# Merging the key and value transfers of a two-block kernel and moving its side jobs to other engines and steps

**Profiler page.** How to read it: one execution, slowest core, us unless ns; L and a number is a source line. 1 busy time by engine, 2 the same in 40 slices (tenths; PEclk the granted TensorE clock), 3 DMA queues, 4 the chain that set the end, 5 groups by cost and what they waited for, 6 DMA issues and landing times.

```text
span 462.3 us, 7936 instructions
## 1 busy us (share of the span) xinstructions
PE 411.7 (89%) x2208; PEld 291.2 (63%) x2208; DVE 355.4 (77%) x923; ACT 318.5 (69%) x930; POOL 253.8 (55%) x277
## 2 busy tenths in 40 slices
PE   8978879899699889988679896897999999999995
PEld 6666757687587667655345444554567777788783
DVE  5768786877998869888948795598856798879763
ACT  4466559788678667776759696798984575686452
POOL 3303257888776777722534364444437874666663
PEclk9999998999999999999979897999999999999998
DMA  6830024374033144350332442621315343433640
GB/s 182 265 115 2 0 94 136 137 283 156 22 112 95 31 151 127 113 153 25 91 89 63 127 134 73 140 70 47 81 46 170 119 137 97 131 118 98 190 124 23
DMA packets 48170, 50.47 MB, mean 109 GB/s; under 512 B 6644, under 2 KB 34876, under 8 KB 48128
## 3 DMA queue, kind: packets, MB, share of 16 engines
q1 hardware_dynamic: 48128, 49.98, 36.0%
HBM read 43.00 MB, written 6.96 MB: 108 GB/s over the span
## 4 chain that ended last, share of the span: by engine, by line
PE 17%; POOL 11%; issue 7%; DVE 7%; ACT 7%; SPq 4%; DMA 3%; POOLq 0%; DVEq 0%
POOL hidl L512 10%; ACT EX L1240 5%; PE P L1590 4%; PE P L1607 4%; SPq L362 3%; DVE nm L955 3%; PE P L1597 3%; PE P L1316 2%; PE P L1318 1%; PE P L1317 1%; DMA attention_rows<-O 1%; PE P L1458 1%; DMA KS<-kv_parts 1%; DVE tmp L1024 1%; DMA kv_parts<-kvs 1%
## 5 line engine op out<-in xcount | busy, mean ns | idle before, releaser
L512 POOL TENSOR_TENSOR hidl<-tmp,hidh 128x512 fp32r<-128x512 f32 x116 | 149.3, 1298 | 66.0 <-ACT hidh L1181 60.7
L1240 ACT ACTIVATE EX<-P 128x256 f32<-128x256 f32 x256 | 95.5, 400 | 29.6 <-PE P L1597 29.3
L1181 ACT ACTIVATE hidh<-tmp 128x512 fp32r<-128x512 f32 (+1 forms) x116 | 73.3, 632 | 59.8 <-DVE tmp L920 29.1
L955 DVE TENSOR_REDUCE nm<-P 128x2 fp32r<-128x512 f32 x128 | 82.8, 680 | 29.3 <-PE P L1590 28.2
L1316 PE MATMUL P<-XH,WH 128*128 128x512 f32 x172 | 74.7, 434 | 4.9 <-DVE tmp L920 3.1
L556 POOL TENSOR_TENSOR qs<-qT,rz 128x128 f32<-128x128 f32 x64 | 25.7, 423 | 82.1 <-DVE rz L963 82.1
L1590 PE MATMUL P<-VS,KS 128*128 128x512 f32 x128 | 60.2, 470 | 10.1 <-DMA KS<-kv_parts 8.4
L1318 PE MATMUL P<-XL,WH 128*128 128x512 f32 x172 | 68.3, 397 | 0.0
L1317 PE MATMUL P<-XH,WL 128*128 128x512 f32 x172 | 67.9, 395 | 0.0
L920 DVE TENSOR_TENSOR tmp<-P,G 128x512 f32<-128x512 f32 x64 | 43.3, 685 | 19.6 <-issue 9.7
L1240 ACT ACTIVATION_READ_ACCUMULATOR EX<-P 128x1 f32 x256 | 57.4, 224 | 0.0
(11 more groups left out here) (144 smaller groups left out, 721.2 us busy)
## 6 DMA issues: line engine op xcount, KB each, us to landing
G<-gate_rows SPq DMA_DIRECT2D x56, 256.0 KB, 3.6
VS<-zero_rows SPq DMA_DIRECT2D x8, 512.0 KB, 5.3
kv_parts<-kvs SPq DMA_DIRECT2D x16, 256.0 KB, 2.9
VS<-kv_parts SPq DMA_DIRECT2D x96, 32.0 KB
KS<-kv_parts SPq DMA_DIRECT2D x96, 32.0 KB
G<-gate_rows SPq DMA_DIRECT2D x8, 224.0 KB, 3.0
G<-gate_rows SPq DMA_DIRECT2D x8, 192.0 KB, 3.3
G<-gate_rows SPq DMA_DIRECT2D x8, 160.0 KB, 3.4
```

The lines of the kernel that those rows point to most:

```text
L512: nc.gpsimd.tensor_tensor(hidl[:, u % 4, :], source, hidh[:, u % 4, :].bitcast(fp32), ALU.subtract).then_inc(s["low_ready"], 1)
L955: v.tensor_reduce(nm1[:, k // UPG % 4, k % UPG, :], P[:, bank_s1(k), :].rearrange("p (j s) -> p j s", j=2), AX.X, ALU.max, negate=True).th ...
L1181: sc.activation(hidh[k, u % 4, :], source[k], ACT.Copy).then_inc(s["high_ready"], 1)
L1240: last = sc.activation(ex1(g, j)[:, h * S:(h + 1) * S], P[:, bank_s1(k), n * S:(n + 1) * S], ACT.Exp, accum_out=Z1[:, g % 4, j, h:h + 1])
```

**Old kernel.**

| what | before |
| --- | --- |
| time, median of three | 467.43 us (466.91 to 468.55) |
| the profiled execution's own time | 464.08 us |
| its span | 462.3 us |
| busy over the span: TensorE, VectorE, ScalarE, Pool | 411.7, 355.4, 318.5, 253.8 us |
| 260 to 280 us: TensorE, VectorE, ScalarE busy, granted clock | 19.77, 18.72, 18.44 us, 1.00 |
| 220 to 240 us: the same | 13.05, 12.60, 11.39 us, 0.83 |
| 280 to 300 us: the same | 14.64, 10.39, 13.38 us, 0.83 |
| context copies on ScalarE (O<-P), 32 of 388 ns | 12.4 us |
| one zero store of 512 KB, issue to landing | 3.0 us |

**Computes.**

```python
x = x + ga * L0_attn(layernorm(x) * (1 + ca) + sa)       # one head, 128 wide
x = x + gb * L0_ffn(layernorm(x) * (1 + cb) + sb)        # 8 experts, top 2, one shared
x = x + ga1 * L1_attn(layernorm(x) * (1 + ca1) + sa1)
x = x + gb1 * L1_ffn(layernorm(x) * (1 + cb1) + sb1)     # 8 experts, top 2, one shared

def L1_attn(x, Wq, bq, Wk, bk, Wv, bv, temperature):     # h = 16 heads, dh = 8
    q = (x @ Wq + bq).reshape(b, h, dh, t)               # a plain reshape, no transpose
    k = (x @ Wk + bk).reshape(b, h, dh, t)
    v = (x @ Wv + bv).reshape(b, h, dh, t)
    attn = softmax(einsum('bhdt,bhds->bhts', k, v) * temperature, axis=-1)
    return einsum('bhdt,bhts->bhds', q, attn).reshape(b, t, d)
```

**Modification.** Three things change together. The parts of keys and values lie in memory as two arrays of rows with four slots (high, high or low, and so on, and a slot of zeros), so that one batch is read with five transfers instead of 24; a tile is written with six instead of one, and the zero slots are written once in the opening. The VectorE copies of the context sums replace ScalarE's. Pool splits keys and values and applies the layer norm in the loop, and many side jobs sit at other steps.

```diff
-        N_CLEAR = 2 * GPB + 2
+        N_CLEAR = 2 * GPB
             sp.dma_start(scratch["zero"], WT[:, :, :].rearrange("p r n -> p (r n)")).then_inc(s["zeros_out"], 16)
+            for k in range(2):
+                for half in range(2):
+                    rows = scratch["kv"][k, half * TOK // 4:(half + 1) * TOK // 4, 3, :, :]
+                    sp.dma_start(rows.rearrange("(p n) h c -> p n (h c)", n=TOK // 4 // 128),
+                                 WT[:, :, :].rearrange("p r n -> p (r n)").rearrange("p (n s) -> p n s", s=S)
+                                 ).then_inc(s["zeros_out"], 16)
...
                     sp.wait_ge(s["kvs_ready"], t + 1)
-                    sp.dma_start(scratch["kv"][:, t * D:(t + 1) * D, :].rearrange("o p c -> p o c"),
-                                 kvs[:, t % KVR, :, :].bitcast(fp32)).then_inc(kv_out[t % KVR], 16)
+                    for k, parts in enumerate(((0, 1, 0), (2, 2, 3))):
+                        for o, part in enumerate(parts):
+                            sp.dma_start(scratch["kv"][k, t * D // 2:(t + 1) * D // 2, o, :, :],
+                                         kvs[:, t % KVR, part, :].bitcast(fp32)
+                                         ).then_inc(kv_out[t % KVR], 16)
...
-                for j in heads:
-                    for dst, parts in ((VS[:, b % 2, :, j, :], (0, 1, 0)), (KS[:, b % 2, :, :], (2, 2, 3))):
-                        for n, o in enumerate(parts):
-                            src = scratch["kv"][o, b * S:(b + 1) * S, :].rearrange(
-                                "(g j d h) c -> j d g (h c)", j=HPG, d=DH, h=2)[j]
-                            sp.dma_start(dst[32 * j + DH * n:32 * j + DH * n + DH].bitcast(fp32), src
-                                         ).then_inc(kv_in[b], 16)
+                keys, values = (scratch["kv"][k, b * S // 2:(b + 1) * S // 2, :, :, :].rearrange(
+                    "(g r) o h c -> (r o) g (h c)", g=GPB) for k in (1, 0))
+                sp.dma_start(KS[:, b % 2, :, :].bitcast(fp32), keys).then_inc(kv_in[b], 16)
+                for j in range(HPG):
+                    rows = slice(32 * j, 32 * j + 32)
+                    sp.dma_start(VS[rows, b % 2, :, j, :].bitcast(fp32), values[rows]).then_inc(kv_in[b], 16)
...
             load_experts_1(0)
-            kv_store(2)
+            kv_store(2, 0)
             kv_load(2)
+            kv_store(2, 1)
             attention_out(0)
             kv_load(3)
             attention_out(1)
+            kv_load(4)
             load_experts_1(1)
-            kv_load(4)
             attention_out(2)
             kv_store(3)
             kv_load(5)
             attention_out(3)
+            kv_load(6)
             load_experts_1(2)
-            kv_load(6)
...
+            def kv_parts(t):
+                pool.wait_ge(s["kvf_ready"], t + 1)
+                pool.wait_ge(kv_out[t % KVR], 96 * (t // KVR))
+                nc.gpsimd.tensor_copy(kvs[:, t % KVR, 0:4:2, :], kvf[:, t % 2, :, :]).then_inc(s["kvs_high"], 1)
+                pool.wait_ge(s["kvs_high"], t - 2 * TPP + 1)
+                nc.gpsimd.tensor_tensor(kvs[:, t % KVR, 1:4:2, :], kvf[:, t % 2, :, :],
+                                        kvs[:, t % KVR, 0:4:2, :].bitcast(fp32), ALU.subtract
+                                        ).then_inc(s["kvs_ready"], 1)
+            def ln_apply(k, p, half):
+                pool.wait_ge(s[f"rstd_ready{k}"], p + 1)
+                pool.wait_ge(s[f"xt_ps{k - 1}"], p + 1)
+                for t in tiles(p)[2 * half:2 * half + 2]:
+                    last = nc.gpsimd.tensor_scalar(SC[:, t, :], X[:, t, :], mv[:, k, t, 0:1],
+                                                   rstd[:, k, t:t + 1], ALU.subtract, ALU.mult)
+                if half == 1:
+                    last.then_inc(s[f"xn_ready{k}"], 1)
...
                 queries(g)
+                if g in (1, 2, 5, 6, 11, 12, 14, 15):
+                    kv_parts(2 * TPP + (1, 2, 5, 6, 11, 12, 14, 15).index(g))
+                if g in (6, 7):
+                    ln_apply(2, NP - 1, g - 6)
+                if g in (16, 17):
+                    ln_apply(3, 0, g - 16)
+                if g in (23, 24):
+                    ln_apply(3, 1, g - 23)
...
             def gate_rows():
                 dve.wait_ge(s["gate_ps"], 1)
                 dve.wait_ge(s["wt_clear"], 1)
-                dve.wait_ge(s["zeros_out"], 16)
+                dve.wait_ge(s["zeros_out"], 80)
                 v.tensor_copy(gr[:, :], P[0:B, bank_mod[1], ROWS_AT:ROWS_AT + 2 * D]).then_inc(s["gate_sb"], 1)
...
+            def outputs(g):
+                b = g // GPB
+                dve.wait_ge(s["c1_ps"], g + 1)
+                if b >= 2 and g % GPB == 0:
+                    dve.wait_ge(ao_out[b - 2], 16 * HPG)
+                v.tensor_copy(O[:, b % 2, g % GPB, :], P[:, BANK_C1, 0:S]).then_inc(s["o1_ready"], 1)
...
                     if i == 1:
-                        if g == 2:
+                        if g in (0, 4):
+                            project_kv(2 * NP - 4 + g // 4)
+                        if g == 3:
                             tokens_back(0, NP - 1)
-                        if g == 6:
+                        if g in (10, 13):
+                            project_kv(2 * NP - 2 + g // 13)
+                        if g == 17:
+                            project_q(NP - 1)
+                        if g in (18, 26):
+                            transpose_tokens(3, g // 26, MISC)
+                        if g == 25:
+                            weights_back(1, 0)
+                    if i == 3:
+                        if g == 8:
                             transpose_tokens(2, NP - 1, MISC)
-                        if g in (0, 3):
-                            project_kv(2 * NP - 4 + g // 3)
-                        if g in (8, 12):
-                            project_kv(2 * NP - 2 + g // 12)
-                        if g in (18, 24):
-                            transpose_tokens(3, g // 24, MISC)
-                        if g in (20, 26):
-                            route(1, g // 26)
-                        if g == 21:
-                            project_q(NP - 1)
-                        if g == 27:
-                            weights_back(1, 0)
+                        if g in (19, 27):
+                            route(1, g // 27)
```

More of the change, by code:

```diff
@@ L173, in two_block_adaln @@
                  "y_sb", "z_ps", "z_read", "g_ps", "u_ps", "gact_ready", "u_read",
-                 "q1_ps", "q1_sb", "kv_ps",
+                 "q1_ps", "q1_sb", "kv_ps", "kvf_ready", "kvs_high",
                  "kvs_ready", "ident_round", "s1_ps", "nm1_ready", "f1_ps", "e1_ready", "rz_ready", "qs_ready", "c1_ps",
@@ L344, in kv_store, with kv_load @@
                     sp.wait_ge(s["kvs_ready"], t + 1)
-                    sp.dma_start(scratch["kv"][:, t * D:(t + 1) * D, :].rearrange("o p c -> p o c"),
-                                 kvs[:, t % KVR, :, :].bitcast(fp32)).then_inc(kv_out[t % KVR], 16)
-            def kv_load(b, heads=range(HPG)):
+                    for k, parts in enumerate(((0, 1, 0), (2, 2, 3))):
[3 more added lines that the diff above has]
+                                         ).then_inc(kv_out[t % KVR], 16)
+            def kv_load(b):
                 for t in (TPB * b, TPB * b + 1):
-                    sp.wait_ge(kv_out[t % KVR], 16 * (t // KVR + 1))
+                    sp.wait_ge(kv_out[t % KVR], 96 * (t // KVR + 1))
                 if b < 2:
@@ L368, in kv_clear @@
                     sp.wait_ge(s["c0_read"], B)
[L369 to L373, removed]
+                    sp.wait_ge(s["zeros_out"], 80)
+                dst = VS[:, n // GPB, n % GPB, :, :].rearrange("p j s -> p (j s)")
                 sp.dma_start(dst.bitcast(fp32), scratch["zero"]).then_inc(s["kv_clear"], 16)
@@ L401, in _ @@
                         kv_clear(e - GR)
-                    if p == 1 and e < GR + 2:
-                        kv_clear(e + GR)
                     if p >= 2 and e == GR + 1:
@@ L575, in _ @@
             for g in range(NG):
-                if g == 4:
+                if g == 5:
                     root(2, NP - 1)
-                if g in (15, 22):
-                    root(3, g // 22)
+                if g in (16, 23):
+                    root(3, g // 23)
                 queries(g)
+                if g in (1, 2, 5, 6, 11, 12, 14, 15):
[6 more added lines that the diff above has]
+                    ln_apply(3, 1, g - 23)
                 if g == 8:
@@ L589, in _ @@
                     i = g - GPP * p
-                    if i in (10, 12):
-                        attention_residual(2 * p + i // 2 - 5)
-                if g in (20, 26):
-                    low_input(1, g // 26)
+                    if i in (10, 13):
+                        attention_residual(2 * p + i // 13)
+                if g in (20, 28):
+                    low_input(1, g // 28)
             for n in range(NP * C1):
@@ L733, in kv_values @@
```

(98 more changed lines are left out.)

**Outcome.** Slower: a run takes 1.8% more time than it did.

The change made the kernel slower: 474.92 us (median of four, 473.40 to 475.49) against 467.17 us for the kernel before (four runs, 461.99 to 468.55), a ratio of 1.0178 with a 95% interval of 1.0132 to 1.0224. The profiled execution took 475.44 us.

What follows compares the result with a forecast made beforehand. The prediction took TensorE as the tightest engine in the second attention, busy 19.77 of 20 us where undisturbed. Its terms, 7 + 2.5 + 4.5 - 3 = 11 us gained, gave 456.5 us, range 448 to 464.

Steps and rivals of the forecast that it cites:

- The stop for load 2: Second attention: TensorE's first stop for keys and values should go, with most of its clock loss, gaining 7 us.
- 24 store issues: Second attention, SyncE: 8.2 us of issues ahead of load 5, data near 283 instead of 285.24 us, gaining 2.5 us.
- Side jobs should find their inputs ready: Second attention: side jobs placed so TensorE finds inputs ready, gaining 4.5 us of waits such as 2.9 us behind VectorE.
- The context copies: Copies (12.4 us) go from ScalarE to VectorE, which sheds parts and norms (about 11 us): no net effect.
- 2 MB of zeros in the opening: Opening: added zero writes end near 30 us, VectorE waits for them before the gate rows, costing 3 us.
- The way to a slower kernel: Stores starve load 5 or gate rows, Pool delays queries, both stops stay, opening loses 5 us: 471 us; slower 0.09.

**Why the prediction was wrong.**

Forecast were 456.5 us and a gain of 11 us; measured was a loss of about 8 us. Load n below is the transfer that reads back the keys and values of batch n for the second attention.

The main cause is SyncE's order in the attention loop: the new layout needs six store issues for a tile, and the 24 of the last pass, 15.76 us in all, stood ahead of load 5. With only that load issued ahead of them the kernel took 467.02 us instead of 474.92, as long as the kernel before within its interval (ratio 1.0025, 1.0000 to 1.0050). The second cause is the opening: with the zero slots written later it took 469.64 us. The two together are worth 11.4 us (463.55 us), or 10.8 us by the ratios, more than the whole loss.

The stop for load 5 was there before the change, however: TensorE waited 3.84 us for it then and 3.80 us now. The issues kept the forecast gain from coming, and that gain alone would have made up for the rest. What the change added lies elsewhere: the loop begins 7.2 us later, and in it TensorE waits 8.3 us for norms by Pool and 4.3 us for copies by VectorE.

- The stop for load 2, the first of the two late loads, should go, with most of its clock loss: 7 us. This was right, and for the reasons named. Counted from the loop's first exponential, load 2 began at 17.9 us where it had begun at 24.9, as it no longer stood behind the stores of tiles 10 and 11, and its issues took 2.5 us instead of 8.3. TensorE's wait fell from 4.5 us to 0.2 us and the granted clock from 220 to 240 us rose from 0.83 to 0.99. But twelve store issues of 8.14 us still stood ahead of it, and most of the gain was lost a few steps later, at 236.8 us, where TensorE stopped 3.8 us for a norm.

- 24 store issues should take 8.2 us, load 5's data should come near 283 us, and 2.5 us be gained. This step failed, and it is the dearest. It priced a store issue at the 0.34 us of a small load issue. The trace of the kernel after has a median of 602 ns for these stores and 15.76 us for the 24, which is 7.6 us more. The landing was taken at about 4 us, for which no row of the kernel before stood; it measured 4.3 to 4.5 us. TensorE went on at 291.99 us, and the clock averaged 0.68 from 280 to 300 us. Instead of 2.5 us gained, 7.9 us (7.1 by the ratios) lay in the load's place alone.

- Side jobs should find their inputs ready, 4.5 us gained. This failed too. The old waits of 2.9 and 1.7 us for VectorE's parts did go, but 8.3 us of waits for Pool's norms came. By the traces the main reason is the order on Pool. It began the two halves of the first norm at 235.1 and 239.0 us, with weight splits of 1.6 us, the splits of keys and values and the queries ahead of and between them; with the norms back on VectorE the halves began at 229.3 and 233.9 us. The norm is also longer on Pool, 796 ns for a tile against a mean of 452 ns on VectorE in the kernel before and 654 ns in the kernel with the norms put back, or 1.8 and 1.2 times. The Trainium skill, page "GPSIMD Engine Reference", section "Elementwise — side-by-side cycle accounting", gives about 2.6 cycles per element for an add of two tensors on this engine against about 1 for VectorE; the norm reads one tensor, and this trace agrees in direction only. Alone the norms' return to VectorE changed nothing (474.33 us), since TensorE then waited 13.8 us for loads instead of 4.8; with zeros late and load 5 early it is worth 4.3 us (463.55 against 459.24 us; 3.6 us by the ratios).

- The context copies should move from ScalarE to VectorE at no net cost. This was wrong in kind: it balanced busy time, where what counts is when the bank comes free. A copy takes about the same on both (388 ns on ScalarE, 372 ns on VectorE), but VectorE makes it behind maxima and denominators, and TensorE waits for it. In the kernel with zeros late, load 5 early and the norms on VectorE, putting the copies back on ScalarE took the time from 459.24 to 455.28 us.

- 2 MB of zeros in the opening should end near 30 us and cost 3 us. This was right in mechanism, place and nearly in time (the gate rows started at 29.61 us). It was too small in size: 5.3 us, or 4.6 us by the ratios. The stop moved the gate rows by 4.1 us, and TensorE's clock behind it averaged 0.56 from 30 to 40 us, a term that the sum left out; in two other kernels with this opening it averaged 0.68 and 0.83.

- The way to a slower kernel was named as starving load 5 and late queries by Pool with both stops kept. Its first half is what happened; one stop went, and Pool's lateness struck the norms and not the queries. It had a chance of 0.09, which was too little for a forecast that rested on one unmeasured issue time.

Without these costs the change is a gain. With the zeros late, load 5 ahead of the stores and the norms and copies on their old engines, the kernel took 455.28 us, 2.5% below the kernel before. That this is near the forecast of 456.5 us is luck, as it is another kernel. What remains open is how the gain divides among the merged loads, the parts by Pool and the new places of the side jobs; they were not run apart. Nor is the share of the low clock in each loss separated from the stop that it follows. The profiles with the zeros late have their first exponential at 201.7 to 203.7 us, still later than 199.8 in the kernel before; with only the zeros late, about 2 us of it lie ahead of the gate rows, where profiles of one opening differ as much, and the rest was not traced.

**What to carry to other kernels.**

When transfers are merged on the read side, count the issues that the layout adds on the write side, with the issue time of a row of that very shape, and look at what stands behind them in the same queue; an urgent load goes ahead of stores that nobody waits for yet. In a loop where several waits are nearly due together, removing one (here the norms, 8.3 us of waits removed and no time gained beyond the noise) can show nothing until the latest of them is removed. A side job moves well only if the engine that takes it can finish it by the step that needs it: the busy time on both sides does not tell.

**What the runs showed of the hardware.**

The length of a SyncE issue did not go with the bytes. The lines of the kernel after (durations min/median/max in ns; the load's from its 512 KB, the stores' from 64 KB each):

```profile
L353 SPq DMA_DIRECT2D kv_parts<-kvs x24: 535/602/951, 269.2 to 284.3; - x24
```

```profile
L368 SPq DMA_DIRECT2D KS<-kv_parts x8: 377/405/526, 190.4 to 313.8; - x8
```

In the median a 64 KB store took 602 ns to issue and a 512 KB load 405, and in the kernel before a 32 KB load took about 302 and a 256 KB store of four parts 434. What in the shape sets it was not tried. In the window of the 24 stores the DMA engines moved some 100 GB/s, and each store landed within 2.0 us in the median, so it appears that the queue was held by the issues and not by the data. The Trainium skill, page "DMA: Bandwidth & Descriptors", section "Bandwidth", advises large batches and calls transfers under 64 KB descriptor-dominated; its figures are of loads issued by Pool. Here a tile's 256 KB in one issue became six times 64 KB, which is just at that size, and the trace shows the price on the issuing side: 3.6 us a tile (6 x 602 ns) instead of 0.4.

In the loop, stops of 3.8 to 4.5 us on TensorE were followed by a lower granted clock each time. Over the 10 us behind such a stop it averaged 0.76 and 0.74 in the kernel before and 0.72 and 0.69 in the kernel after, and where two stops came 4.8 us apart it averaged 0.68 from 280 to 300 us. With two waits for copies of at most 0.5 us it stayed at 1.00 (260 to 280 us of the kernel after).
